# Where and how the last 12 planes are summed and maximised in a graph network's edge aggregation

## The diff under test

GpSimd, which has nothing to do behind its last scatter, adds each half's planes: 12 to 6, then 6 to 3, and TensorE sums 3 of them and not 6. VectorE no longer adds planes; in place of four folds in SBUF it takes the maximum over the 12 ranks in one reduction whose result lies in PSUM, and the maximum with `run_max` reads that. A half's load waits for TensorE's sum of the half two before, for all halves. The addition of b2 to x waits until the last scatter has landed.

```diff
@@ constants
-    last_steps = 1 + len(levels(depth[LAST]))
+    last_steps = 2
     HALF_LAST = depth[LAST] // 2
+    QUARTER_LAST = HALF_LAST // 2
+        last_peak = peak_ps[:, 256:256 + COLS]
@@ sync
                 def load_last(f):
                     p = q * PAIRS + (pair_base[LAST] + f // 2)
                     sp.wait_ge(win_raised, p * 2 + (f % 2 + 1))
-                    if f < 2:
-                        sp.wait_ge(unit_summed, p * 2 + (f % 2 + 1))
+                    sp.wait_ge(unit_summed, p * 2 + (f % 2 + 1))
                     load_half(LAST, f, 0, f % 2)
@@ gpsimd
+                def sum_quarters(f):
+                    h = f % 2
+                    p = q * PAIRS + (pair_base[LAST] + f // 2)
+                    pool.wait_ge(win_loaded[h], p * 16 + 16)
+                    if f >= 2:
+                        pool.wait_ge(unit_summed, p * 2 + (h + 1))
+                    nc.gpsimd.tensor_tensor(paired[:, h, :, :], win[:, h, 0:HALF_LAST, :],
+                                            win[:, h, HALF_LAST:2 * HALF_LAST, :], ALU.add).then_inc(halves_added, 1)
+                    pool.wait_ge(halves_added, q * HALVES + (f + 1))
+                    nc.gpsimd.tensor_tensor(paired[:, h, 0:QUARTER_LAST, :], paired[:, h, 0:QUARTER_LAST, :],
+                                            paired[:, h, QUARTER_LAST:HALF_LAST, :], ALU.add).then_inc(quarters_added, 1)
+
+                for f in range(HALVES):
+                    sum_quarters(f)
                 end_pass(pool, q, end)
@@ tensor
-                    pe.wait_ge(pairs_added, q * HALVES + (f + 1))
+                    pe.wait_ge(quarters_added, q * HALVES + (f + 1))
...
-                    for r in range(HALF_LAST):
+                    for r in range(QUARTER_LAST):
                         last = nc.tensor.matmul(last_sums[h], ident_f[:, :], paired[:, h, r, :], start=False,
-                                                stop=(r == HALF_LAST - 1))
+                                                stop=(r == QUARTER_LAST - 1))
@@ vector
                 def take_max(f, steps):
                     h, col = f % 2, f * SLOTS
-                    left, done = depth[LAST], 1
-                    for folded, kept in levels(depth[LAST]):
-                        nc.vector.tensor_tensor(raised[:, h, 0:folded, :], raised[:, h, 0:folded, :],
-                                                raised[:, h, left - folded:left, :], ALU.max).then_inc(unit_step, 1)
-                        done += 1
-                        dve.wait_ge(unit_step, steps + done)
-                        left = kept
+                    if f > 0:
+                        dve.wait_ge(half_peaked, q * HALVES + f)
+                    nc.vector.tensor_reduce(last_peak, raised[:, h, 0:depth[LAST], :].rearrange("p r n -> p n r"),
+                                            axis=AXIS_X, op=ALU.max).then_inc(unit_step, 1)
+                    dve.wait_ge(unit_step, steps + 2)
                     mine = run_max[:, col:col + SLOTS, :]
-                    nc.vector.tensor_tensor(mine, mine, raised[:, h, 0, :].rearrange("p (b f) -> p b f", f=FEAT), ALU.max)\
+                    nc.vector.tensor_tensor(mine, mine, last_peak.rearrange("p (b f) -> p b f", f=FEAT), ALU.max)\
                         .then_inc(half_peaked, 1)
                     dve.sem_inc(sum_folded, 1)
...
                 dve.wait_ge(x_loaded, q * (16 * (len(X_SPANS) + 1)) + 16 * (len(X_SPANS) + 1))
+                dve.wait_ge(edges_sent[GROUPS - 1], q * (CHUNKS * 16 * GROUP) + CHUNKS * 16 * GROUP)
                 nc.vector.tensor_tensor(x_sb[:, :].rearrange("p (b n) -> p b n", n=NODE_OUT),
...
                     dve.wait_ge(win_loaded[h], p * 16 + 16)
-                    if f >= 2:
-                        dve.wait_ge(unit_summed, p * 2 + (h + 1))
-                    nc.vector.tensor_tensor(paired[:, h, :, :], win[:, h, 0:HALF_LAST, :],
-                                            win[:, h, HALF_LAST:2 * HALF_LAST, :], ALU.add).then_inc(pairs_added, 1)
                     mask = last_masks[h].rearrange("p (r b) -> p r b", b=SLOTS)
```

More of the change, by code:

```diff
@@ L88, in build @@
     HALF_LAST = depth[LAST] // 2
-    assert HALF_LAST * 2 == depth[LAST]
+    QUARTER_LAST = HALF_LAST // 2
+    assert QUARTER_LAST * 4 == depth[LAST]
     src_view = src.rearrange("(p t) -> p t", p=P)
@@ L214, in build @@
         win_raised = sem("win_raised")
-        pairs_added = sem("pairs_added")
+        halves_added = sem("halves_added")
+        quarters_added = sem("quarters_added")
         unit_summed = sem("unit_summed")
```

## The computation

```python
seg_sum = segment_sum(edge_attr, row, 12500)     # 400000 edges x 32 features, row = src
seg_max = segment_max(edge_attr, row, 12500)
cnt = segment_sum(ones(400000, 1), row, 12500)
seg_mean = seg_sum / maximum(cnt, 1)
seg_max = where(cnt > 0, seg_max, 0)
h = concatenate([seg_sum, seg_max, seg_mean, u[0] for all], axis=1)   # 97 wide
h = relu(h @ W1 + b1)                                                 # 128 wide
return x + h @ W2 + b2                                                # 12500 x 64
```

## Baseline

| | us |
|---|---|
| time, median of 3 runs | 4179.78 (4178.42 to 4182.02) |
| span of the profiled execution | 4182.5 |
| GpSimd busy | 3047.7 (73%) |
| TensorE matmuls busy | 2945.1 (70%) |
| VectorE busy | 2474.7 (59%) |
| ScalarE busy | 1835.6 (44%) |
| share of GpSimd's L443 (scatter) in the chain that ended last | 47% |

### Its profile

The page is one execution under the profiler, slowest core; times in us unless marked ns, Lnnn a source line. Parts: engine busy times, 40 slices in busy tenths (PEclk is TensorE's granted clock), DMA queues, the critical chain, the costliest instruction groups (busy, mean ns, idle before and its releaser), DMA issues.

```text
span 4182.5 us, 86513 instructions
## 1 busy us (share of the span) xinstructions
PE 2945.1 (70%) x19988; PEld 2213.7 (53%) x19988; DVE 2474.7 (59%) x10126; ACT 1835.6 (44%) x5913; POOL 3047.7 (73%) x3143
## 2 busy tenths in 40 slices
PE   5677668876666666666666678777886777768757
PEld 3455446654444444444444456666665555546645
DVE  5466438863333333333343368888885777748867
ACT  4444444454444444444444444444444444443435
POOL 5777777777777777777777777777777777777740
PEclk8577558865555555555555578888886888858878
DMA  7899974411111111111111143433322333224434
GB/s 297 334 381 376 344 276 119 119 26 26 25 26 26 26 26 26 26 26 26 25 26 26 47 116 105 119 107 118 105 80 67 85 95 94 66 61 122 126 91 135
DMA packets 410045, 454.49 MB, mean 109 GB/s; under 512 B 65003, under 2 KB 381461, under 8 KB 409621
## 3 DMA queue, kind: packets, MB, share of 16 engines
q1 hardware_dynamic: 309876, 401.37, 29.2%
q0 software_dynamic: 100000, 51.40, 5.1%
HBM read 221.50 MB, written 231.02 MB: 108 GB/s over the span
## 4 chain that ended last, share of the span: by engine, by line
POOL 47%; issue 22%; DVE 12%; PE 10%; DMA 7%; POOLq 1%; ACT 1%; DVEq 1%; SPq 0%; ACTq 0%
POOL sorted_rows L443 47%; DVE peak_ps L819 4%; DMA sorted_rows<-edges,position 4%; PE misc_ps L535 3%; DMA edges<-in_edge_attr 3%; PE start_ps L504 2%; DVE raised L802 2%; PE place_ps L508 1%; DVE picked L748 1%; PE same_ps L477 1%; DVE raised L831 1%; PE place_ps L510 1%; DVE hot_owner L739 1%; ACT start_sb L627 1%; PE same_ps L480 1%
## 5 line engine op out<-in xcount | busy, mean ns | idle before, releaser
L443 POOL DMA_INDIRECT sorted_rows<-edges,position x3125 | 3038.8, 972 | 982.6 <-issue 937.3
L508 PE MATMUL place_ps<-start_sb,lent 98*128 98x128 bf16 x3125 | 858.9, 275 | 968.0 <-DVE rank_f L748 965.0
L627 ACT ACTIVATE start_sb<-start_ps 98x128 bf16<-98x128 f32 x3125 | 867.5, 278 | 1210.3 <-PE place_ps L510 597.0
L748 DVE CUSTOM_DVE_ANT_0 picked<-place_ps,hot_owner 128x128 bf16<-128x128 f32 x3125 | 864.4, 290 | 411.3 <-PE place_ps L510 356.7
L504 PE MATMUL start_ps<-hot_owner,hot_block 128*98 128x128 bf16 x3125 | 945.6, 303 | 176.1 <-ACT start_sb L627 133.8
L508 PEld LDWEIGHTS place_ps<-start_sb,lent 98*128 98x128 bf16 x3125 | 390.5, 125 | 1064.7 <-DVE rank_f L748 1045.1
L510 PE MATMUL place_ps<-hot_owner,lent 128*128 128x128 bf16 x3125 | 873.7, 280 | 0.0
L504 PEld LDWEIGHTS start_ps<-hot_owner,hot_block 128*98 128x98 bf16 x3125 | 470.7, 151 | 756.0 <-ACT start_sb L627 631.8
L760 DVE SCALAR_TENSOR_TENSOR position<-rank_c,src_f 128x5 int32<-128x5 f32 x625 | 104.0, 166 | 1182.4 <-DMA sorted_rows<-edges,position 1142.1
L480 PE MATMUL same_ps<-lent 98*128 98x128 bf16 x3125 | 706.0, 285 | 0.0
L648 ACT ACTIVATE lent<-hot_t_ps 98x256 bf16<-98x256 bf16 x625 | 239.8, 384 | 1018.6 <-PE hot_t_ps L464 1017.9
(11 more groups left out here) (84 smaller groups left out, 1732.2 us busy)
## 6 DMA issues: line engine op xcount, KB each, us to landing
sorted_rows<-zeros SPq DMA_DIRECT2D x110, 1568.0 KB, 17.1
win<-sorted_rows SPq DMA_DIRECT2D x56, 1344.0 KB
edges<-in_edge_attr SPq DMA_DIRECT2D x625, 80.0 KB
sorted_rows<-edges,position POOLq DMA_INDIRECT x3125
win<-sorted_rows SPq DMA_DIRECT2D x28, 1008.0 KB
win<-sorted_rows SPq DMA_DIRECT2D x14, 1680.0 KB
win<-sorted_rows SPq DMA_DIRECT2D x14, 1568.0 KB
win<-sorted_rows SPq DMA_DIRECT2D x14, 896.0 KB
```

What stands on the lines that cost most here:

```text
L443: nc.gpsimd.indirect_dma_start(out=rows[:, :], out_offset=bass.IndirectOffsetOnAxis(ap=position[:, t:t + 1], axis=0), in_=edges[:, k, j * ...
L508: nc.tensor.matmul(place_slot(j), hot_block_t[:, slot, j * P:(j + 1) * P], start_sb[:, j, :], start=True, stop=False)
L627: nc.scalar.activation(start_sb[:, j, :], start_ps[0:BLOCKS, 0:P], ACT.Copy)\
L748: nc.vector.tensor_tensor_reduce(out=picked[:, j, :], in0=place_slot(j), in1=hot_owner[:, t, :], scale=1.0, scalar=0.0, op0=ALU.mult, op1= ...
```

## Expected

The prediction took VectorE to bound the kernel behind the last scatter; 15 us from 14 halves at 1.1 us each plus 5 us from the stopped scatter made 20 us less: 4160 us, between 4151 and 4174 (8 chances in 10).

## Measured

The kernel now needs 0.52% more time.

| | before | after |
|---|---|---|
| time, median (us) | 4180.9 (4178.42 to 4182.79, 4 runs) | 4203.53 (4201.39 to 4205.21, 4 runs) |
| ratio, 95% interval | | 1.0052 (1.004 to 1.0064) |
| span of the profiled execution (us) | 4182.5 | 4203.1 |
| GpSimd busy (us) | 3047.7 | 3127.9 |
| VectorE busy (us) | 2474.7 | 2478.5 |

The account below looks back on a forecast made before the run.

Parts of the forecast that it names:

- one stopped scatter: On the chain near the end of scattering: 5.7 us too long beside a 1.34 us scatter; 5 us counted as saved.
- GpSimd's additions only where they run: In the halves: GpSimd's additions, priced by no row, may hold VectorE up, with some 0.5 us a half lost.
- the reduction over 12 ranks: In each half on VectorE: one reduction over 2688 elements replaces four folds of 3.30 us, taken at 2.96 us.
- VectorE sets the pace of the halves: Behind the last scatter: 14 halves every 8.80 us, nearly all VectorE's own work; ScalarE and TensorE wait for it.
- Moving it behind the last scatter: Addition of b2 to x: its 6.67 us fit under the first load of 6.51 us; gain counted as 5 us.
- two instructions of VectorE and GpSimd stop each other: In the halves: the mask, with two SBUF operands, may wait for a GpSimd addition, as a scatter took 7.07 us.
- such waits: In each half: VectorE held up by GpSimd's additions, some 0.5 us lost of the 1.9 us saved.
- the chain through TensorE and ScalarE: In each half: a little more of VectorE's 1.9 us saving lost to this chain, leaving 1.1 us.
- the 7.7 us forecast: Time of a half: 8.80 us before, of which the change gives back 1.1 us, 15 us over 14 halves.
- The fear that GpSimd would set the pace: In the halves: two GpSimd additions with stops exceed 9.5 us; at 10 us, 4192 us; slower by over 0.2%: 0.05.
- the allowance for waits: In each half: some 0.5 us for GpSimd's hold-ups and a little for the chain, cutting 1.9 us to 1.1.

## Looking back

### Why the prediction was wrong

The forecast was 4160 us (4151 to 4174); measured were 4203.5 us, 22.6 us slower than before.

**The main cause** is that GpSimd's program now holds additions of two tensors, and each of its 3125 scatters got longer, by 7 to 10 ns on the mean, though all of them run ahead of the first addition. The kernel before with nothing but one addition of one column (0.20 us of work) behind its last scatter took 26.6 us more (4207.8 beside 4181.2 us); in its trace the last scatter starts 23.8 us later, and the rest is no larger than the spread between runs of one kernel. With 28 of them it took 25.6 us more; with 28 memsets in their place it took what the kernel before takes (4181.5 beside 4181.8 us). And in the kernel after without GpSimd's additions (VectorE adds the planes instead) the scatters took 28.1 us less in all (3025.9, not 3054.0), and the last started at 4018.9, not 4046.9. GpSimd's scatters are 49% of the chain that ended last, so this is paid in full. The forecast let the scattering stage stand but for one stopped scatter; it priced GpSimd's additions only where they run, and put what they do to the scatters at nothing. That step failed, and it alone turns the sign: without those 26.6 us the kernel would have been about 4 us faster than before. The runs show that the kind of instruction counts and neither its work nor its number. Why an addition slows scatters that run before it stays open: they don't show through which part of GpSimd it acts, nor whether another kind of arithmetic, or another instruction that reads two tensors, would do the same.

**The second miss is the size of one term.** The forecast took the reduction over 12 ranks at 2.96 us, from an instruction on as many elements that lie next to each other. It takes 4.83 us: more than the 3.30 us of the four folds it replaced. The values it reads one after the other lie 896 bytes apart (224 values of 4 bytes). With the reduction made to read neighbours, in the otherwise unchanged kernel after, it took 2.95 us and the kernel 4183.2 us, 20.3 us less. The distance is thus what costs, at the two distances tried. This agrees with the Trainium skill, "SBUF — State Buffer", section "Door 1: The DMA port swizzle", where accesses that stay in a 16-byte line run at full rate and each crossing to another line costs.

**What held.** VectorE sets the pace of the halves: it is busy 123.1 of the 133.6 us between 4058.9 and 4192.5 in the kernel after. (TensorE was granted a lower clock there, 0.79 of full speed and not 0.93, but VectorE waited for its results only 9.2 us, 8.8 before.) The addition to x next to the scatters did stop one, which took 7.07 us. The forecast set it against a scatter of 1.34 us and so saw 5.7 us too many; against the usual 0.96 us it is 6.1. Moving it behind the last scatter gains: alone it made the kernel 7.0 us faster (forecast: 5), since its 6.7 us fit under the first load. That two instructions of VectorE and GpSimd stop each other held too: in the kernel after the first mask, 0.25 us else, took 3.05 us, beside GpSimd's first addition of 3.01 us, and the other 13 took their usual time. By the Trainium skill, "SBUF — State Buffer", section "Who interferes with whom", an instruction of VectorE with two SBUF inputs contends with one of GpSimd that reads SBUF, because its second input comes through the shared read interface; the trace agrees. The forecast took 0.5 us a half off for such waits and 0.3 for the chain through TensorE and ScalarE, 11.2 us in all; the mask's waits came to 2.8 us, and a half hardly lost more (8.84 us, where the measured instructions make 8.79 - 1.56 + 1.53 = 8.76). With the faster reduction the masks waited 8.5 us in all, 0.6 us a half, and a half cost 7.53 us, near the 7.7 us forecast (8.8 - 1.1). The fear that GpSimd would set the pace, with over 9.5 us a half, fell: its additions take 3.04 + 1.62 = 4.66 us.

**The sum with the measured terms**: 26.6 us for the addition in GpSimd's program, -7.0 us for the later addition to x, and for the halves 14 x (4.83 - 3.30) = +21.4 us, 14 x -1.56 = -21.8 us and +2.8 us for the first mask. That is 22.0 us; 22.6 were measured, which is closer than the spread of the runs lets one expect (4 us for each kernel). Against the forecast of 20 us less, the slower scatters make +26.6 us, the reduction 14 x (4.83 - 2.96) = +26.2, the larger gain of the later addition to x -2.0, and the allowance for waits that was not used up 2.8 - 11.2 = -8.4: 42.4 of the 42.6 us between.

### What to carry to other kernels

"An idle engine can take this for nothing" has to be tested on the whole span, not on the stretch where the work is moved to: put one tiny instruction of the new kind into the old kernel and time it, above all where the engine runs thousands of equal instructions on the critical path. Compare the minimum and the median of an untouched, often repeated instruction in both traces before looking at the part that was edited. The mean says what it adds up to: here the median moved by up to 13 ns where the mean moved by 9.5. And price a reduction by the distance between the values it reads in turn, not by their number alone; a chain of folds over neighbouring values can be the cheaper form, as here, with 3.30 us against 4.83.

### What the hardware showed that I had not expected

- One addition of two tensors in GpSimd's program, run after all the scatters, raised the fastest of 3125 indirect scatters from 954 or 955 ns to 963, and with 28 to 967 ns. Without additions, in four kernels, the median was 958 or 962 ns, with them, in four, 967 or 971 ns; the mean was 968 to 972 ns without and 976 to 982 ns with. Memsets did nothing of the kind.
- A reduction by VectorE of 2688 values a partition to 224 took 4.83 us with 896 bytes between the values read in turn, and 2.95 us with neighbours.
- A mask of 84 values a partition, 0.25 us alone, took up to 3.06 us beside GpSimd's additions, and a scatter up to 8.3 us beside the 6.7 us addition to x. With that addition behind the last scatter no scatter took over 1.63 us.
